# Turning the attention probabilities on VectorE: one transpose for two neighbouring turns

## The diff under test

VectorE's transpose takes the probabilities of turns i and i+1 (both in the same PB buffer, side by side) in one instruction: 128x1024 words instead of twice 128x512. It is issued in the turn in which the second of the two was turned before (the turn's number is even); the turn ahead of it has no transpose. The counts of sTD, of which each now stands for two turns, are halved.

```diff
-            eng.wait_ge(sTD, NSTEP - 4)
+            eng.wait_ge(sTD, NSTEP // 2 - 2)
...
-                    eng.wait_ge(sTD, 16 * G + 16)
+                    eng.wait_ge(sTD, 8 * G + 8)
...
-                    eng.wait_ge(sTD, 4 * (R - 3))
+                    eng.wait_ge(sTD, 2 * (R - 3))
...
-                    eng.wait_ge(sTD, NSTEP - 12)
+                    eng.wait_ge(sTD, NSTEP // 2 - 6)
...
-            def flip(i):
+            def flip_pair(i):
                 R, c, G, beta = i // 4, i % 4, i // 16, i % 16
-                eng.wait_ge(sRS, i + 1)
+                eng.wait_ge(sRS, i + 2)
                 if G >= 2:
                     eng.wait_ge(sAV, G - 1)
-                eng.transpose(PT[G % 2].bitcast(F32).rearrange("p (b q) -> p b q", b=16)[:, :, beta * 32:(beta + 1) * 32],
-                              PB[R % 4][:, c * 1024:(c + 1) * 1024].bitcast(F32)
-                              .rearrange("p (t i v) -> p t v i", t=8, v=2)).then_inc(sTD, 1)
+                eng.transpose(PT[G % 2].bitcast(F32).rearrange("p (b j q) -> p j b q", b=16, j=16)[:, beta:beta + 2, :, :],
+                              PB[R % 4][:, c * 1024:(c + 2) * 1024].bitcast(F32)
+                              .rearrange("p (t i v) -> p t v i", t=16, v=2)).then_inc(sTD, 1)
...
-                if 0 <= s - FLAG < NSTEP:
-                    flip(s - FLAG)
+                if 0 <= s - FLAG < NSTEP and (s - FLAG) % 2:
+                    flip_pair(s - FLAG - 1)
```

## The program it belongs to

```python
x = layernorm(x + attn(x, wq, wk, wv, wo))     # x: (4, 4096, 2048) f32
x = layernorm(x + ffn(x, A, B, Wr, br))

# attn: 16 heads of 128, 4096 keys, no scaling of the scores
scores = jnp.einsum('bqhd,bkhd->bhqk', xq, xk)
probs = jax.nn.softmax(scores.astype(jnp.float32), axis=-1).astype(xq.dtype)
out = jnp.einsum('bhqk,bkhd->bqhd', probs, xv).reshape(bsz, seqlen, dim)
return out @ wo.T
# ffn: 8 experts of rank 64, one chosen for each row by its router logits
```

## The kernel as it stood

| | |
|---|---|
| measured, three runs | 2758.3, 3084.36, 2765.77 us; median 2765.77 |
| profiled execution's span, slowest core | 2756.9 us |
| spans of the eight cores | 2740.7 to 2756.9 us, granted clock 0.978 to 0.982 |
| PE, DVE, ACT, POOL busy, share of the span | 91%, 77%, 63%, 50% |
| VectorE's maxima, L724 | 1024 of 1220 ns |
| VectorE's transposes, L745 | 1024 of 712 ns (768 from big, 256 from pb) |
| attention turns, 300 to 2200 us | 885 maxima in 1900 us: one turn in 2.15 us |

### Profiler output for the unedited kernel

One profiled execution on the slowest core, in us unless ns is written; L12 is line 12 of the kernel. 1 busy time (PEld: TensorE's weight loads), 2 busy tenths in 40 slices (PEclk: granted clock), 3 DMA queues, 4 the chain that ended last, 5 costly groups with the idle time before them and its releaser, 6 DMA issues.

```text
span 2756.9 us, 108202 instructions; the slowest of 8 cores (2740.7 to 2756.9 us)
## 1 busy us (share of the span) xinstructions
PE 2518.8 (91%) x44096; PEld 1484.4 (54%) x44096; DVE 2111.9 (77%) x3136; ACT 1727.3 (63%) x3090; POOL 1389.6 (50%) x1864
## 2 busy tenths in 40 slices
PE   5668889999999999999999999999999977999995
PEld 2335554556655556666665666656566632344442
DVE  0057877888888998989889888998999899445554
ACT  1145665666667676767667666776777666356565
POOL 0025655556666666666666666666666677300000
PEclk9889999999999999999999999999999999999998
DMA  8996755675544444444434444444433345633211
GB/s 140 150 180 127 165 116 154 151 189 151 181 129 159 121 159 121 159 127 153 151 129 151 136 144 141 147 151 151 147 135 130 131 93 113 131 90 90 72 54 77
DMA packets 87658, 372.03 MB, mean 135 GB/s; under 512 B 4736, under 2 KB 21248, under 8 KB 78720
## 3 DMA queue, kind: packets, MB, share of 16 engines
q1 hardware_dynamic: 77376, 260.20, 26.4%
q0 software_dynamic: 9792, 104.89, 22.3%
HBM read 428.03 MB, written 41.94 MB: 170 GB/s over the span
## 4 chain that ended last, share of the span: by engine, by line
PE 77%; DMA 9%; issue 6%; DVE 5%; ACT 3%; POOL 1%; DVEq 0%; ACTq 0%; POOLq 0%
PE psP L405 34%; PE psO L405 15%; PE psS L450 13%; DMA big<-xch 9%; PE psD L496 8%; DVE row_stats L724 3%; PE psH L557 2%; PE psE L571 2%; PE psP L430 1%; ACT big L618 1%; ACT big L610 1%; PE psX L405 1%; DVE big L745 1%; PE psT L531 0%; POOL pb L293 0%
## 5 line engine op out<-in xcount | busy, mean ns | idle before, releaser
L724 DVE TENSOR_REDUCE row_stats<-psS 128x1 f32<-128x1024 f32 x1024 | 1248.8, 1220 | 430.9 <-PE psS L450 383.4
L405 PE MATMUL psP<-big 128*32 128x512 bf16 x20480 | 1374.8, 383 | 120.8 <-DMA big<-xch 89.6
L618 ACT ACTIVATE big<-psS,row_stats 128x1024 bf16<-128x1024 f32 x768 | 856.7, 1115 | 532.8 <-DVE row_stats L724 532.2
L405 PEld LDWEIGHTS psP<-big 128*32 128x32 bf16 x20480 | 665.1, 97 | 486.6 <-issue 166.1
L293 POOL TENSOR_SCALAR big<-big,row_stats,rden 128x1024 bf16<-128x1024 bf16 x768 | 913.5, 1194 | 1.4 <-issue 0.9
L450 PE MATMUL psS<-big 128*32 128x512 bf16 x8192 | 686.8, 382 | 49.5 <-ACT big L618 28.8
L405 PE MATMUL psO<-big 128*32 128x512 bf16 x8192 | 698.2, 394 | 5.4 <-issue 5.0
L745 DVE STREAM_TRANSPOSE big<-big 128x512 f32<-128x512 f32 x768 | 546.7, 712 | 0.8 <-POOL big L293 0.7
L275 POOL TENSOR_TENSOR row_stats<-least,row_stats 128x4 f32<-128x4 f32 x256 | 50.9, 199 | 792.4 <-DVE least L731 792.4
L450 PEld LDWEIGHTS psS<-big 128*32 128x32 bf16 x8192 | 286.2, 95 | 254.1 <-issue 94.4
L618 ACT ACTIVATE pb<-psS,row_stats 128x1024 bf16<-128x1024 f32 x256 | 285.5, 1115 | 190.6 <-DVE row_stats L724 190.4
(11 more groups left out here) (80 smaller groups left out, 1355.1 us busy)
## 6 DMA issues: line engine op xcount, KB each, us to landing
big<-xbf SPq DMA_DIRECT2D x100, 2048.0 KB, 9.0
big<-xch POOLq DMA_DIRECT2D x28, 2048.0 KB, 16.8
big<-wh POOLq DMA_DIRECT2D x15, 1536.0 KB, 14.3
xbf<-big SPq DMA_DIRECT2D x8, 2048.0 KB, 16.0
adram<-ost SPq DMA_DIRECT2D x64, 128.0 KB, 9.0
big<-woch POOLq DMA_DIRECT2D x4, 2048.0 KB, 40.5
big<-adram SPq DMA_DIRECT2D x4, 2048.0 KB, 14.4
y<-big SPq DMA_DIRECT2D x8, 1024.0 KB, 4.3
```

The lines of the kernel that those rows point to most:

```text
L405: mm = eng.matmul(out[32 * a:32 * a + 32, :], lhsT[:, 32 * a:32 * a + 32], rhs, start=start, stop=stop)
L618: eng.activation(PB[R % 4][:, c * 1024:(c + 1) * 1024], psS[:, (s % 2) * 1024:(s % 2 + 1) * 1024], AF.Exp, bias=negm[:, b + c:b + c + 1], ...
L724: eng.reduce_max(negm[:, b:b + 1], psS[:, (s % 2) * 1024:(s % 2 + 1) * 1024], axis=AX.X, negate=True).then_inc(sM, 1)
```

## Measured

About level: a run takes 0.5% more time than it did.

| | before | changed |
|---|---|---|
| median of 20 runs | 2766.01 us | 2780.15 us |
| profiled execution's span, slowest core | 2756.9 us | 2769.8 us |
| median span of die 0, die 1 | 2747.7, 2750.2 us | 2761.8, 2761.8 us |
| VectorE busy | 2111.9 us | 2033.5 us |

The changed kernel takes 1.005 times as long (95% interval 1.0036 to 1.0065): slower by about 14 us, while VectorE works 78 us less. In some executions of any kernel the cores of one die show a lower granted clock and take longer; ratios, and the means of the eight cores given further down, leave these out, medians don't.

A forecast was written before the change was run, and what follows sets the result against it. The prediction took TensorE to bound the kernel from 300 to 2200 us. From 2765.8 us it took off 4 us for the last head and added 12 us for the T units, rounded down to 2772 us, range 2752 to 2798.

The forecast's parts named there:

- TensorE bounds the attention turns: From 300 to 2200 us TensorE bounds the kernel; VectorE waits 186.0 us for scores, so VectorE time saved buys nothing.
- The pair costs 1.24 us, at worst 1.40: On VectorE, one transpose for two turns, where one of 512 words takes 0.70 us: estimated 1.24 us, 1.40 at worst.
- The last head gives back 4 us: In the last head's turns, without projections, 19 pairs at 0.17 us give 3 us, all 64 turns 5; taken as 4.
- The odd turn's maximum starts 0.5 us later: With the pair in even turns, the next maximum and its exponential start about 0.5 us later, 0.7 at worst.
- The T units (which transpose V) of turns 26 and 42: Two T units a head follow an odd exponential; 15 heads times 2 times 0.5 us: 15 us at most, 12 taken.
- The sum has no other term: For the whole kernel, 2765.8 - 4 + 12, rounded down a little to 2772 us; no change by the 2% bound.

## Afterwards

### Why the time rose little, as forecast, and yet twice as much

The forecast was 2772 us, 6 us more than before, in a range of 2752 to 2798 us; the kernel took 2780.15 us, 1.005 times the time before (1.0036 to 1.0065), about 14 us more.

The main cause is lateness. VectorE now turns the probabilities of both turns together, in the even turn, so the maximum of the odd turn starts 1.06 us after its scores and no longer 0.79 us. With this lateness taken away (the maxima of even turns taken over 512 of 1024 words, in the kernel with and without the pair), the pair cost -1.1 us (95% interval -5.5 to 3.3) on the mean of the eight cores. With the two single transposes of before put together in the even turn, so that VectorE's instructions stay the old ones and the odd maximum is late (1.10 us after its scores), the kernel took 8.2 us more (5.3 to 11.0). How the lateness reaches TensorE is shown in part: most of the lost time is seen in the trace ahead of **TensorE's own instruction loads**, but when these stalls were taken away about half of the loss stayed.

Point by point:

- *TensorE bounds the attention turns, so VectorE time saved there buys nothing, and TensorE loses nothing there to the exponential.* Half right. VectorE worked 78 us less and nothing of it came back in heads 2 to 14. But time taken off VectorE at the right place is worth a lot: with the maxima of even turns over half the words, the kernel before ran in 0.983 of its time, 40 us or more less. The step looked at TensorE's waits for psS alone; with that edit its waits for an emptied projection bank fell from 23.4 to 10.3 us and the stalls for its instructions from 42.7 to 31.2 us.
- *The pair costs 1.24 us, at worst 1.40.* Right: 1.27 and 1.25 us on the mean, by the buffer it reads, against twice 0.71 us. The Trainium skill, "VectorE: DVE Perf Modes", section "The TRN2 errata", says that a single large tile pays the fixed latency once and many small tiles pay it for each tile; the trace agrees.
- *The last head gives back 4 us.* Too much: 121.0 to 119.6 us. TensorE's waits there for ScalarE's exponential were 34.5 us and are still 31.5 us, so I read that the round of maximum, exponential and scores over two halves of psS sets the pace once VectorE has more room.
- *The odd turn's maximum starts 0.5 us later.* Right direction, half the size: 0.27 us on the mean. A part of the pair falls into time in which VectorE would have waited.
- *The T units (which transpose V) of turns 26 and 42 wait 0.5 us longer for the bank that ScalarE empties, 15 us in all at most, 12 us likely.* This is the term that was mis-sized. The two turns grew by 0.03 and 0.10 us in the median, 1.9 us over fifteen heads. The mechanism exists: with the pair moved to odd turns, the T units' turns 7 and 55 grew by 0.33 us each, 10 us over fifteen heads, and turns 26 and 42 shrank. The size was wrong: I took the whole estimated lateness as wait, and little of it arrived there.
- *The sum has no other term.* Here a cause was missing: TensorE's instructions themselves. They come as 16 KB packets, 256 instructions each, one every 6.4 us; after a long gap TensorE goes on about 2.4 us after such a packet started. In heads 2 to 14 the gaps of over 0.4 us that end so, the stalls for instructions, rose from 42.7 to 53.3 us, while these heads took 11.6 us more; without gaps ahead of T units, some of which end so by chance, they rose from 37.6 to 46.1 us.

So the time came near the forecast partly by luck: the term of 12 us measured about 2, and a loss of more than 8 us that the sum didn't have stood in its place.

What links the transposes to the instruction loads? With the lateness taken away, the kernels with and without the pair have stalls of 30.9 and 31.2 us. With the reloads of x cut from 2048 to 64 KB, stalls fell to 14.4 and 13.9 us. So the added stalls need both the lateness and the transfers that the instruction loads meet. But not all of the lost time needs the transfers: with the small reloads the pair still cost 6.9 us (0.4 to 13.3, three executions each). The rival, that VectorE's new instructions or chance made the loss, falls: with the pair and without the lateness there is no loss, and with the old instructions put together there is one. The link between, that a queue which passes its waits 0.20 us later starts its loads 0.17 us later, is measured at both ends and argued in the middle. On this the Trainium skill, "Runtime: NRT & Kernel Launch", section "Instruction fetch mechanics", says that each engine's sequencer fetches its next 16 KiB block of 256 instructions by its own DMA queue while it executes the current one. The packets' number and size agree (356 for 91134 instructions). It calls the cost "mostly hidden"; in this kernel 65 us of stalls were in sight before the change and 80 us after, in heads 0 to 14.

Open: of the 7.1 us that remained in heads 2 to 14 with small reloads, about 3 are at the T units, next to nothing is stalls for instructions, and some 4 are other gaps whose cause isn't shown. On a chip with a granted clock of 0.915 to 0.959 the pair measured 1.0019 (0.9977 to 1.0060): no loss is shown there. Both transfers and lateness were changed for whole kernels, so the shares of single turns are readings of the traces, not experiments.

### What to carry to other kernels

A longer instruction on an engine with slack isn't free if something stands behind it in a short round: merging two instructions saves their fixed cost once and delays what comes next by up to the length of the second; ask who waits behind it, and who runs ahead on the strength of it. Where TensorE issues small matmuls (32 columns of weights, some 40 instructions a microsecond with their weight loads), count its instruction stream as a transfer like the others: 16 KB every 6.4 us here. "Issue" in the waits of the bounding engine, with pieces of 2 to 4 us in the middle of a group, was the sign here to look at the instruction queue.

### What the runs showed of the hardware

- After a long gap TensorE goes on 2.4 us (median) after the start of the packet with its next instructions; in the kernel before, 98 of 100 such packets start between 2.2 us ahead and 4.6 us behind the start of the 256 instructions ahead of those that they bring. Where 20 to 100 packets of data started in the 3 us ahead of that start, 12% of the loads started over 3.6 us behind it; where none did, 1.5%. With the reloads of x cut to 64 KB the mean start moved from 0.8 us behind to 0.8 us ahead.
- TensorE's waits count only idle time between modelled ends. A matmul is put at 0.38 us while the next one may start 0.05 us later, so a gap of up to 0.3 us doesn't show. The lengths of turns, from the starts of their first matmuls, do show it.
